# A decoder of six stages on one core: zeroing and loading moved into the first attentions, and an expert stage whose products are added in pairs on GpSimd

## The chip, the cores and the metric

The kernel runs on one core of one Trainium2 chip. The core has TensorE (matmuls, called PE in the rows, its weight loads PEld), VectorE (DVE), ScalarE (ACT), GpSimd (POOL) and SyncE (SP), which issues most DMAs; GpSimd issues the rest. The metric is the device time of one execution in microseconds (us); the number compared is the median of several runs.

## The reference

Two decoder layers over x of 64 batches x 128 positions x 128 features, all in float32. Each layer adds three blocks to x, each fed with a layer norm of x:

```
x = x + linear_attention(ln(x))          # a0: elu+1 features, causal, 16 heads of 8
x = x + cross_attention(ln(x), ctx)      # c0: softmax over 120 context rows
x = x + experts(ln(x))                   # f0: 8 heads of 16 dims, 16 experts, top 2
x = x + rotary_attention(ln(x))          # a1: softmax, 16 heads
x = x + weighted_cross_attention(ln(x))  # c1: log abundance added to the scores
x = x + mixture(rms_norm(ln(x)))         # f1: 8 experts, top 2, gated
```

The block f0, which most of the change is about:

```
h = ln(x) @ Wm + bm;  t = h.reshape(tokens * 8, 16)
w = softmax(t @ expert_emb);  topw, topi = top_k(w, 2)
hmid = gelu(einsum('td,edi->tei', t, W1) + b1)       # 16 experts, 64 hidden
eo = einsum('tei,eio->teo', hmid, W2) + b2
out = sum of topw * eo[topi], reshaped to x, @ Wo + bo
```

## The kernel before, in words

x stays in SBUF (x_sb, 4.2 MB) for the whole run. One stage follows the other, each in a block of its own, with a barrier of all engines between blocks; inside a block every engine runs its own list of instructions, in the order written, held only by semaphores. The stages are a0, c0, f0, a1, c1, f1. Ahead of them stands `setup_constants` (L1729 to L1751: small constants on GpSimd, and on SyncE four DMAs for x and one for `abundance`), and ahead of a0 and again ahead of a1 stands `setup_stacks` (L1756 to L1787), a block that zeroes the tiles into which attention places its heads: `k_stack`, `q_hi`, `k_blocks` on GpSimd, `q_blocks` on VectorE. In the first of these SyncE also waits for all of x.

An attention (`attention_phase`) works through 32 steps of two batches. SyncE first issues the weights (L381 on), VectorE takes the statistics (L571), ScalarE the root (L455), VectorE normalises (L583), TensorE transposes and projects, ScalarE copies (L519, in a1 L516), and the high and low parts of the queries and keys travel by DMA into the zeroed tiles (L282 to L307 and others), from which TensorE takes its scores (L872). a1 also turns its weights on VectorE before its first step (`set_up`, L607 to L628) and sends two turned biases back through a DMA (L394).

f0 (`experts_phase`) works through 16 steps of four batches (512 tokens), in three overlapping steps t, M = t-1 and O = t-2. `run_steps` writes steps 0 to 2 out, loops over two at a time, and writes out 15 to 17. In each step every engine passes 32 pairs n; what it does besides the experts is written with the n at which it stands. The expert work of M is TensorE's `first_layer` (two hidden matmuls a pair, L1306), ScalarE's Gelu (L1119), TensorE's `second_layer` (L1314) at n % 4 of 1 and 2, for the unit before, and VectorE's `weigh` (L1174), which multiplies the experts' outputs with the routing weights `spread`: two products `prod` a unit, eight units, numbered so that units 2k and 2k+1 are the two halves of the experts for the same heads. `combine` (L1323) sums products over experts with a matmul into the one PSUM bank `misc`; before, the even unit's and the odd unit's products go in one behind the other (start, then stop), in four calls a step. The routing of t runs beside it: `take_h` (L1184, L1186), `route_logits` (L1343), `choose_top` and `key_first` (L1190 to L1196), tanh and two squares on ScalarE, `root_of` (L1210, a reciprocal of 128x512, and L1212), `mark_first`, `top_second`, `key_second`, `share_of`, `mark_chosen` (L1199 to L1233), `transpose_chosen`, and `wT` (L1282), which SyncE writes to DRAM and reads back 16-fold as `spread`. `combT` (L1256), `project_out` (L1351) and `add_y` (L1239) finish O. The single bank `misc` is what all of these share, so their order is fixed by the n at which they stand.

## Time and profile before

| | us |
|---|---|
| median of 3 timed runs (3156.8 to 3175.9) | 3169.3 |
| the profiled execution | 3133.3 |
| its span | 3131.6 |
| start to the first statistics of a0 | 28.1 |
| f0, from the first hidden matmul to the last addition | 838.4 to 1525.9 |
| a1's first transposed input taken | 1554.4 |
| busy: PE, DVE, ACT, POOL | 2752.7, 2191.2, 1730.5, 1161.7 |

A busy share is an average over stages with different bounds; what a change in f0 is worth is read inside a step of f0. In the rows, the first number of a line in order of time is its start in us from the span's start, the second its length; behind the operation stand out<-in, the shape and the count, and in brackets the idle time of the engine ahead of it and what ended it. Records of TensorE overlap, so the distance between starts is what a group costs. An fp32 matmul leaves two records. The stage's prefix stands ahead of a tile's name without its digit: a_ is a0 or a1, f_ is f0 or f1; f_w_raw is w1_raw, part of which serves as `den` and `inv`.

### The profile page before, as it was taken

The numbers are of one execution on the slowest core, as the hardware profiler recorded it, in microseconds if no ns is written. First come the engines' busy times: TensorE is split into PE (matmuls) and PEld (weight loads), VectorE is DVE, ScalarE is ACT, GpSimd is POOL, SyncE is SP. The second block draws the span as 40 slices with busy tenths as digits, with TensorE's granted clock in tenths as the row PEclk, the third lists the DMA queues.
The fourth block names the chain that finished last, engine by engine and source line by source line (L and its number), as shares of the span: only waits on it lengthen the run. The fifth ranks groups of instructions, "written<-read, shape, count | busy, mean of one in ns | idle before, by whom it ended". The sixth has DMA issues, their size and how long they took to land. (4 is left out here: it accounts for less than half of the span.)

```text
span 3131.6 us, 73549 instructions
## 1 busy us (share of the span) xinstructions
PE 2752.7 (88%) x21344; PEld 1644.4 (53%) x21344; DVE 2191.2 (70%) x5403; ACT 1730.5 (55%) x3579; POOL 1161.7 (37%) x2002
## 2 busy tenths in 40 slices
PE   4989799999398888988488989979999599999997
PEld 2555455555122222222155555545556388888886
DVE  5888677776667777777477767757777566666664
ACT  2444356665278888888456656646666333333332
POOL 4455466665101010100277767746667300000000
PEclk9999899999599999999789899989999899999999
DMA  4555355554465566655277777735555300000001
GB/s 100 80 76 79 65 100 97 94 97 75 85 122 114 115 124 134 130 119 118 37 83 77 77 76 80 84 65 97 98 95 99 79 1 1 0 0 0 0 0 54
DMA packets 220713, 237.16 MB, mean 76 GB/s; under 512 B 138317, under 2 KB 185423, under 8 KB 216243
## 3 DMA queue, kind: packets, MB, share of 16 engines
q1 hardware_dynamic: 165811, 152.95, 29.0%
q0 software_dynamic: 54784, 82.76, 16.4%
q8 instruction: 59, 0.97, 0.1%
q14 instruction: 59, 0.48, 0.1%
HBM read 84.65 MB, written 8.39 MB: 30 GB/s over the span
## 5 line engine op out<-in xcount | busy, mean ns | idle before, releaser
L1119 ACT ACTIVATE f_act_out<-f_hid 128x512 f32<-128x512 f32 x1024 | 530.1, 612 | 118.8 <-PE f_hid L1306 117.9
L529 ACT ACTIVATE c_probs<-c_bank 120x512 f32<-120x512 f32 x512 | 298.8, 599 | 218.1 <-PE c_bank L872 210.4
L689 DVE TENSOR_REDUCE c_negmax<-c_bank 128x4 f32<-128x480 f32 x512 | 333.1, 653 | 96.3 <-PE c_bank L860 85.8
L1512 ACT ACTIVATE f_silu<-f_bank 128x512 f32<-128x512 f32 x256 | 151.6, 598 | 350.9 <-PE f_bank L1639 350.7
L1174 DVE SCALAR_TENSOR_TENSOR f_prod<-f_exp,f_b,f_spread 128x512 f32<-128x512 f32 x256 | 187.3, 744 | 170.0 <-PE f_exp L1314 150.7
L872 PE MATMUL a_bank<-stacks_q_blocks,stacks_k_stack 96*128 96x512 f32 (+1 forms) x512 | 270.9, 530 | 23.4 <-DMA stacks_q_blocks<-a_q_parts 14.4
L1314 PE MATMUL f_exp<-f_act_out,f_w 128*32 128x512 f32 x2048 | 279.0, 617 | 8.5 <-DVE f_prod L1174 7.5
L1306 PE MATMUL f_hid<-f_h_stack,f_w 50*128 50x512 f32 x1024 | 235.6, 487 | 45.8 <-ACT f_act_out L1119 44.3
L1609 DVE TENSOR_TENSOR f_h<-f_bank,f_silu 128x512 f32<-128x512 f32 x256 | 174.0, 689 | 129.0 <-ACT f_silu L1512 73.1
L1306 PEld LDWEIGHTS f_hid<-f_h_stack,f_w 50*128 50x128 f32 x1024 | 92.1, 187 | 322.8 <-ACT f_act_out L1119 281.8
L1646 PEld LDWEIGHTS f_bank<-f_wd,f_h 128*128 128x128 f32 x2048 | 248.0, 191 | 9.9
L1646 PE MATMUL f_bank<-f_wd,f_h 128*128 128x128 f32 x2048 | 248.8, 275 | 0.0
L860 PE MATMUL c_bank<-stacks_k_blocks,stacks_q_hi 128*128 128x480 f32 x512 | 230.0, 452 | 12.4 <-DMA stacks_k_blocks<-c_k_parts 10.5
L872 PE MATMUL c_bank<-stacks_q_blocks,stacks_k_stack 97*120 97x512 f32 x512 | 239.3, 467 | 0.8 <-ACT c_probs L529 0.5
L884 PE MATMUL c_bank<-c_probs,c_v_ext 120*32 120x128 f32 x4096 | 217.2, 285 | 7.9 <-ACT c_outT L467 1.1
L689 DVE TENSOR_REDUCE a_negmax<-a_bank 128x4 f32<-128x512 f32 x256 | 172.7, 681 | 72.0 <-PE a_bank L860 71.2
L884 PE MATMUL a_bank<-a_probs,a_v_ext 128*32 128x128 f32 x4096 | 217.8, 289 | 4.4 <-POOL a_v_ext L436 3.6
L1471 POOL TENSOR_TENSOR x_sb<-x_sb,f_xn 128x512 f32 (+1 forms) x16 | 22.5, 1408 | 535.0 <-DVE f_xn L1537 523.8
L297 POOL DMA_DIRECT2D stacks_q_blocks<-c_q_parts x256 | 141.2, 558 | 198.4 <-PE c_bank L872 196.9
L1637 PE MATMUL f_bank<-f_x_hi,f_w_hi 128*128 128x512 f32 x512 | 212.2, 414 | 0.0
L290 POOL DMA_DIRECT2D stacks_q_blocks<-a_q_parts x256 | 147.5, 582 | 149.6 <-PE a_bank L872 132.1
L529 ACT ACTIVATE a_probs<-a_bank 128x512 f32<-128x512 f32 x256 | 147.3, 594 | 99.0 <-PE a_bank L872 98.3
(239 smaller groups left out, 5906.6 us busy)
## 6 DMA issues: line engine op xcount, KB each, us to landing
f_spread<-f_scratch SPq DMA_DIRECT2D x256, 256.0 KB, 8.2
stacks_k_stack<-c_k_parts POOLq DMA_DIRECT2D x192, 120.0 KB, 4.6
stacks_q_blocks<-c_q_parts POOLq DMA_DIRECT2D x512, 32.0 KB, 2.6
stacks_q_blocks<-a_q_parts SPq DMA_DIRECT2D x384, 32.0 KB
stacks_q_blocks<-a_q_parts POOLq DMA_DIRECT2D x384, 32.0 KB, 3.6
stacks_k_stack<-a_k_parts POOLq DMA_DIRECT2D x96, 128.0 KB, 5.0
f_h_stack<-f_h_parts SPq DMA_DIRECT2D x96, 128.0 KB, 13.9
stacks_q_hi<-c_q_parts SPq DMA_DIRECT2D x64, 128.0 KB
```

The costliest lines, as they stand in the source:

```text
L529: act.activation(probs[:keys, n, :], scoreT_ps[n % 2][:keys, :], ACT.Exp, scale=scale).then_inc(probs_ready, 1)
L689: dve.tensor_reduce(out=negmax[:, B.ring, :].rearrange("p (j q) -> p j q", j=4)[:, :, g * G + b], in_=score_ps[n % 2][:, 0:4 * keys].rearr ...
L860: pe.matmul(score_ps[n % 2][:, 0:4 * keys], head(q_hi[B.ring][:], g, b, SEQ), heads4(k_blocks[B.ring][:], g, b, keys), start=True, stop=Tr ...
L872: pe.matmul(scoreT_ps[n % 2][:keys, :], head(k_stack[C.ring][0:rows], g, b, keys), heads4(q_blocks[C.ring][0:rows], g, b, SEQ), start=True ...
L884: pe.matmul(out_ps[32 * j:32 * j + 32, g * SEQ:(g + 1) * SEQ], v_ext[:keys, s.ring, b, 4 * g + j, :], probs[:keys, n, j * SEQ:(j + 1) * SE ...
L1119: act.activation(act_out[:, k % 16, :], hid_ps[:, k % HID_BANKS, :], ACT.Gelu).then_inc(act_ready, 1)
L1174: dve.scalar_tensor_tensor(out=prod[:, u % 4, g, :], in0=exp_ps[:, g, :], scalar=b2[:, half:half + 1], in1=spread[s.ring][:, 4 * jj + 2 * ...
L1306: pe.matmul(hid_ps[:, (2 * n + g) % HID_BANKS, :], w1[at:at + ROWS, 128 * c:128 * c + 128], h_stack[s.ring][at:at + ROWS, row, :], start=T ...
L1314: pe.matmul(exp_ps[32 * i:32 * i + 32, g, :], w2[:, 4 * half + i, :], act_out[:, (8 * u + 2 * i + g) % 16, :], start=True, stop=True, tile ...
L1609: dve.tensor_tensor(h[:, n % 4, :], u_ps[n % 2][:], silu[:, n % 2, :], ALU.mult).then_inc(h_ready, 1)
L1637: pe.matmul(ps[:], w_hi[:, col:col + 128], x_h, start=True, stop=False)
L1646: last = pe.matmul(y_ps[e % 2][:, b * EMB:(b + 1) * EMB], h[:, 2 * (e % 2) + c, b * SEQ:(b + 1) * SEQ], wd[:, e, c, :], start=(c == 0), st ...
```

## The change

`setup_stacks` keeps only its tiles; the zeroing is the first thing that GpSimd and VectorE do inside a0 and a1 (argument `fresh`), and what writes or sends into those tiles for the first time waits for the semaphores `zeroed` and `blocks_zeroed`. x and `abundance` are issued by SyncE inside a0, behind a0's five weight loads; VectorE waits for the first quarter of x before its first step and for the rest in step 2. In f0 GpSimd adds the product of the even unit to that of the odd one (`add_halves`, two additions of 128x512 for each of four pairs of units), and `combine` takes the sum, in two calls a step where there were four, each matmul complete by itself. `route_logits` stands at n = 3, ahead of the older step's combination, where it stood at n = 7 behind it; the rest of the routing and of the finishing moves with it.

```diff
+                if x_dram:
+                    n = BATCH // 4
+                    for part in range(4):
+                        sp.dma_start(x_sb[:, part * n:(part + 1) * n, :], ...).then_inc(x_rest if part else x_quarter, 16)
+                    sp.dma_start(const["abundance"][:CTX, :], x_dram["abundance"]).then_inc(x_rest, 16)
+                if fresh:
+                    sp.wait_ge(zeroed, 8)
+                    sp.wait_ge(blocks_zeroed, 2)
...
+                if fresh:
+                    for r in range(2):
+                        dve.memset(raw_words(q_blocks[r][:]), 0.0).then_inc(blocks_zeroed, 1)
+                if x_dram:
+                    dve.wait_ge(x_quarter, 16)
                 run_steps(dve, step)
...
+                def add_halves(s, pair):
+                    even, odd = (2 * pair) % 4, (2 * pair + 1) % 4
+                    for g in range(2):
+                        pool.wait_ge(prod_ready, s.count(2 * UNITS, 4 * pair + 3 + g))
+                        pool.tensor_tensor(prod[:, odd, g, :], prod[:, even, g, :], prod[:, odd, g, :], ALU.add).then_inc(pair_sum, 1)
...
-                def combine(s, part, half):
-                    pe.wait_ge(prod_ready, s.count(2 * UNITS, 8 * part + 2 * half + 6))
-                    for u in (4 * part + half, 4 * part + half + 2):
+                def combine(s, part):
+                    pe.wait_ge(pair_sum, s.count(8, 4 * part + 4))
+                    for pair in (2 * part, 2 * part + 1):
...
-                            pe.matmul(..., prod[:, u % 4, g, :], start=(half == 0), stop=(half == 1),
+                            pe.matmul(..., prod[:, (2 * pair + 1) % 4, g, :], start=True, stop=True,
```

What stands at which pair n of a step, before and after:

| engine, work | before | after |
|---|---|---|
| TensorE: logits, rest of O's combination, project_out | 7; 0 and 4; 13 | 3; 7; 11 |
| TensorE: transpose_chosen, M's first combination | 23; 17 and 20 | 20; 24 |
| TensorE: next input transposed, projected | 26, 29 | 27, 31 |
| VectorE: take_h, choose_top and key_first | 30 of the step before, 8 | 0, 4 |
| VectorE: combT; root_of, mark_first, top_second | 5; 12, 12, 13 | 8; 8, 9, 12 |
| VectorE: add_y, key_second, share_of, mark_chosen | 15, 16, 17, 20 | 12, 13, 14, 17 |
| VectorE: normalise next, wT, combA | 24, 24, 21 | 20, 21, 25 |
| ScalarE: tanh, square, square | 10, 14, 15 | 6, 11, 12 |

VectorE's reciprocal and the products around it stand so in a written-out step of f0 before (f_prod is a product of `weigh`):

```order
L1174 SCALAR_TENSOR_TENSOR f_prod<-f_exp,f_b,f_spread 128x512 x2
L1210 RECIPROCAL f_w_raw<-f_w_raw 128x512
L1212 SCALAR_TENSOR_TENSOR f_expd<-f_expd,f_w_raw 128x512
L1199 TENSOR_TENSOR f_first<-f_keyed,f_top 128x512
L1201 SCALAR_TENSOR_TENSOR f_shifted<-f_first,f_shifted 128x512
L1204 TENSOR_REDUCE f_top<-f_shifted 128x32
L1205 TENSOR_TENSOR f_second<-f_shifted,f_top 128x512
L1174 SCALAR_TENSOR_TENSOR f_prod<-f_exp,f_b,f_spread 128x512 x2
```

and so after the change, where the line numbers have moved (L1174 is now L1223):

```order
L1223 SCALAR_TENSOR_TENSOR f_prod<-f_exp,f_b,f_spread 128x512 x2
L1307 TENSOR_TENSOR f_combT<-f_misc,f_combA 128x512
L1259 RECIPROCAL f_w_raw<-f_w_raw 128x512
L1261 SCALAR_TENSOR_TENSOR f_expd<-f_expd,f_w_raw 128x512
L1248 TENSOR_TENSOR f_first<-f_keyed,f_top 128x512
L1250 SCALAR_TENSOR_TENSOR f_shifted<-f_first,f_shifted 128x512
L1223 SCALAR_TENSOR_TENSOR f_prod<-f_exp,f_b,f_spread 128x512 x2
L1253 TENSOR_REDUCE f_top<-f_shifted 128x32
L1254 TENSOR_TENSOR f_second<-f_shifted,f_top 128x512
L1288 TENSOR_TENSOR x_sb<-f_misc,x_sb 128x512
L1270 TENSOR_TENSOR f_keyed<-f_second,f_rank 128x512
L1271 TENSOR_REDUCE f_top<-f_keyed 128x32
```

The combination of both accumulators, combT, has come between a product and the reciprocal, and top_second behind the next products, with add_y and key_second.

GpSimd's whole list of one written-out step before:

```order
L1069 TENSOR_TENSOR f_h_parts<-f_hT,f_h_parts 128x512
L1072 TENSOR_TENSOR x_sb<-x_sb,f_bo 128x512
L1078 TENSOR_SCALAR f_w_raw<-f_expd 128x512
L1083 TENSOR_TENSOR f_expd<-f_expd,f_top 128x512
L1069 TENSOR_TENSOR f_h_parts<-f_hT,f_h_parts 128x512
```

and after:

```order
L1108 TENSOR_TENSOR f_h_parts<-f_hT,f_h_parts 128x512
L1100 TENSOR_TENSOR f_prod<-f_prod 128x512 x2
L1115 TENSOR_SCALAR f_w_raw<-f_expd 128x512
L1100 TENSOR_TENSOR f_prod<-f_prod 128x512 x2
L1122 TENSOR_TENSOR f_expd<-f_expd,f_top 128x512
L1100 TENSOR_TENSOR f_prod<-f_prod 128x512 x2
L1127 TENSOR_TENSOR x_sb<-x_sb,f_bo 128x512
L1100 TENSOR_TENSOR f_prod<-f_prod 128x512 x2
```

Four pairs of additions (L1100) have come in: units 6 and 7 of O first, then units 0 to 5 of M, and the bias (L1127) has moved behind the share step (L1122).

## Rows read from the trace of the kernel before

**Rows 1.** The page, its first line.

```profile
span 3131.6 us, 73549 instructions
```

**Rows 2.** Stretches of f0: length, busy per engine (records), clock, DMA share, GB/s.

```profile
884.00:1480.40 596.40, 536.60 (x3496) 167.27 (x3495) 428.69 (x610) 482.86 (x939) 58.52 (x56) 0.98 0.63 123
1097.30:1140.50 43.20, 39.06 (x252) 12.05 (x252) 30.86 (x45) 34.46 (x67) 4.30 (x5) 0.96 0.62 121
1140.50:1182.60 42.10, 37.57 (x252) 11.84 (x252) 30.71 (x45) 34.50 (x67) 4.06 (x5) 1.00 0.63 125
1122.00:1123.00 1.00, 1.00 (x8) 0.09 (x8) 0.97 (x2) 0.00 (x0) 0.00 (x0) 0.50 0.00 0
```

**Rows 3.** Groups, 884 to 1480.4: count | busy, mean ns | idle before, releaser.

```profile
L1119 ACT ACTIVATE f_act_out<-f_hid 128x512 f32<-128x512 f32 x897 | 464.8, 612 | 92.6 <-PE f_hid L1306 91.9
```

**Rows 4.** Order of time, TensorE, one step: start, length, instruction, [idle, releaser].

```profile
1146.05 1.06 PE L1323 MATMUL f_misc<-f_prod,f_gather 128*32 128x512 f32 x8 [0.28 <-DVE f_prod L1174]
1147.05 0.50 PE L1306 MATMUL f_hid<-f_h_stack,f_w 50*128 50x512 f32 x2
1147.47 1.07 PE L1314 MATMUL f_exp<-f_act_out,f_w 128*32 128x512 f32 x8
...
1163.74 1.07 PE L1314 MATMUL f_exp<-f_act_out,f_w 128*32 128x512 f32 x8 [0.59 <-DVE f_prod L1174]
```

**Rows 5.** Order of time, VectorE, the same step.

```profile
1155.89 3.34 DVE L1210 RECIPROCAL f_w_raw<-f_w_raw 128x512 f32<-128x512 f32 x1
...
1162.94 1.41 DVE L1174 SCALAR_TENSOR_TENSOR f_prod<-f_exp,f_b,f_spread 128x512 f32<-128x512 f32 x2 [0.20 <-DVE f_second L1205]
```

**Rows 6.** Order of time, GpSimd, the same step.

```profile
1140.34 1.28 POOL L1069 TENSOR_TENSOR f_h_parts<-f_hT,f_h_parts 128x512 fp32r<-128x512 f32 x1 [15.01 <-DVE f_h_parts L1186]
1141.58 1.28 POOL L1072 TENSOR_TENSOR x_sb<-x_sb,f_bo 128x512 f32 x1
```

**Rows 7.** Order of time, 829 to 832, GpSimd and VectorE.

```profile
829.81 1.37 POOL L1083 TENSOR_TENSOR f_expd<-f_expd,f_top 128x512 f32<-128x512 f32 x1 [9.59 <-DVE f_top L1218]
830.31 1.42 DVE L1231 TENSOR_TENSOR f_chosen<-f_first,f_second 128x512 f32<-128x512 f32 x1
```

**Rows 8.** Line 1231: records, least, median and most ns.

```profile
L1231 DVE TENSOR_TENSOR f_chosen<-f_first,f_second x16: 691/691/1420, 830.3 to 1468.3; 128x512 f32<-128x512 f32 x16
```

**Rows 9.** Order of time, the kernel's start.

```profile
1.00 9.94 SPq L1734 DMA_DIRECT2D x_sb<-in_x  x4
...
15.04 0.95 POOL L1776 MEMSET stacks_k_stack<- 128x1024 f32 x1 [12.99 <-POOLq L1729]
...
28.07 0.48 DVE L571 BATCH_NORM_STATS2 a_stats<-x_sb 128x6 f32<-128x128 f32 x2
...
32.62 0.38 ACT L519 ACTIVATE a_lnT<-a_bank 128x256 f32<-128x256 f32 x1 [3.02 <-DMA a_bo<-in_a_bo]
...
36.38 3.05 SPq L290 DMA_DIRECT2D stacks_q_blocks<-a_q_parts  x4
...
48.05 1.22 PE L872 MATMUL a_bank<-stacks_q_blocks,stacks_k_stack 96*128 96x512 f32 x2 [5.53 <-DMA stacks_q_blocks<-a_q_parts]
```

**Rows 10.** Stretch 12 to 16 of the start, columns as in rows 2.

```profile
12.00:16.00 4.00, 0.00 (x0) 0.00 (x0) 0.03 (x1) 0.00 (x0) 0.95 (x2) 1.00 1.05 289
```

**Rows 11.** Order of time, from f0 to a1.

```profile
1525.19 0.69 DVE L1239 TENSOR_TENSOR x_sb<-f_misc,x_sb 128x512 f32<-128x512 f32 x1 [1.76 <-PE f_misc L1351]
1527.24 0.95 POOL L1776 MEMSET stacks_k_stack<- 128x1024 f32 x1 [60.79 <-POOLq L62]
...
1528.16 3.47 DVE L1786 MEMSET stacks_q_blocks<- 128x4096 f32 x1 [2.28 <-PEq L62]
...
1544.90 0.20 DVE L607 TENSOR_SCALAR a_query_f<-const_ident 128x64 f32<-128x64 f32 x1 [2.47 <-DMA a_bv<-in_a_bv]
...
1554.42 0.45 ACT L516 ACTIVATE a_lnT<-a_bank 128x128 f32<-128x128 f32 x2 [12.63 <-DMA a_bk<-a_rot_b]
```

More of the change, by code:

```diff
@@ L109, with attention_phase @@
 }
-def attention_phase(nc, kind, tag, x_sb, const, stacks, dram):
+def attention_phase(nc, kind, tag, x_sb, const, stacks, dram, fresh, x_dram=None):
     cross = kind in ("cross", "weighted")
@@ L502, in group_q @@
                 def group_q(t):
+                    if fresh and t.static and t.off == 0:
+                        act.wait_ge(zeroed, 8)
                     act.wait_ge(q_in[t.ring], t.half(16 * 4, 1))
@@ L672, in group_keys @@
                 def group_keys(B):
+                    if fresh and B.static and B.off == 0:
+                        dve.wait_ge(zeroed, 8)
                     wait_landed(dve, "key_parts", B, 1)
@@ L707, in step @@
                 def step(t):
+                    if x_dram and t.static and t.off == 2:
+                        dve.wait_ge(x_rest, 64)
                     if t.static and t.off == -3 and linear:
@@ L1727, in setup_constants @@
         ("zero", [128, 1]), ("abundance", [128, BATCH]))}
[L1728 removed]
+    made = ctx.enter_context(nc.semaphore("made"))
     with nc.Block() as block:
[L1730 to L1735 removed]
         @block.gpsimd
```

219 lines of the change are left out of this document (107 added, 112 removed).

## The prediction

> **What bounds the kernel now.** I read the page first, then a table of stretches with the busy time of each engine, then the groups and the order of time inside one step of the stage f0, and last the two places where a stage begins. The span is 3131.6 us [rows 1]. The change touches three places: the start of the kernel, the passage from f0 to a1, and the 680 us of f0 itself.
>
> In f0 a step of four batches takes 42.6 us on average: 14 whole steps lie between 884.0 and 1480.4. They come in two kinds, 42.1 us at a granted clock of 1.00 and 43.2 us at 0.96. In the first kind TensorE is busy for 37.6 us, ScalarE for 34.5, VectorE for 30.7, GpSimd for 4.1 [rows 2]. So TensorE is the bound, with some 4.5 us of stalls in a step. ScalarE waits for TensorE's hidden layers 92 us over 14 steps (6.6 a step) [rows 3]. TensorE's wait for a product of VectorE before 1163.74 shows where its deepest stall ends: VectorE had been at its routing steps since the reciprocal of 3.34 us at 1155.89, and made the product only at 1162.94 [rows 4, 5].
>
> **What f0 gains on TensorE.** A combination (eight matmul records of L1323) holds TensorE from 1146.05 to 1147.05, 1.0 us, and here it had waited 0.28 us more for its product [rows 4]. A step has four, and will have two, since GpSimd adds the products of the even and the odd unit first. That takes 2.0 us from 37.6: 35.6 us of work in a step.
>
> **What f0 pays.** Eight additions of 128x512 go to GpSimd. Its tensor_tensor of that shape took 1.28 us, and the next began 1.24 us behind [rows 6], so 8 x 1.24 = 9.9 us on an engine with 4.1 us of work: no bound by itself. The price is in VectorE's order, which I walked through from the rows, with 0.43 us for a pair of hidden matmuls (1147.05 to 1147.47) and 1.0 us for a second-layer group, 0.72 us for an elementwise VectorE step of 0.69, 0.7 us for a product (two took 1.41) [rows 4, 5].
> - Pair 7 to pair 13. After the one combination of the older step VectorE runs combT, the reciprocal, the root, two marking steps and a product: 0.1 + 0.7 + 3.4 + 0.6 + 1.4 + 0.8 = 7.0 to 7.3 us. TensorE has six hidden pairs, two second-layer groups and the projection out: 5.7 us. Stall 1.5 us. ScalarE idles there too, since its squares wait for the root.
> - Pair 17. Between the products of units 1 and 2 VectorE has top_second, add_y and key_second, 3.5 us; the second layer of unit 3 comes some 1.4 us too early, and its other half 0.2.
> - Pair 20. The transposes of the chosen weights wait for mark_chosen: 0.5 us.
> That is 3.6 us, so the step would be 35.6 + 3.6 = 39.2 us.
>
> **Two engines at one door.** The trace has one collision of the kind that the additions will make often. At 829.81 GpSimd began a tensor_tensor while VectorE ran another; VectorE's next one, two operands from SBUF, took 1.42 us, against 0.69 for the median of the same line, and ended 0.55 us behind GpSimd's [rows 7, 8]. So one waits for the other to end. Products are spared, as one input of theirs is in PSUM. In my walk three collisions lie on the chain that TensorE waits for: the pair of additions of units 0 and 1 against top_second or key_second (0.65 to 1.25 us), GpSimd's share step against mark_chosen (0.45 us), and the additions of units 2 and 3 against the normalisation of the next input, which stands ahead of wT, for which the combination at pair 24 now waits (0.9 us of stall). Together 2.0 to 2.6 us, with which the step is 35.6 + 3.6 + 2.1 = 41.3 us.
>
> The Trainium skill, "SBUF — State Buffer", Who interferes with whom, says that a VectorE instruction with two SBUF inputs contends with a GpSimd instruction that reads SBUF, and the later one blocks until the first is done. The one collision here agrees with it, and it speaks against this change; without that rule the step would be the 39.2 us above.
>
>
> The clock: in every second step it falls, and those steps are 1.1 us longer; between 1122 and 1123 it stood at 0.50, the lower level of 1.2 GHz, right behind that step's deep stall [rows 2]. The new stall at pair 17 is as deep, so I add half of 1.1: 41.8 us against 42.6, 0.8 us a step, 11 us over 14 steps. The first step with combinations loses one (1 us, more at a lower clock) and the last full one two and their waits (2.5 us); the tail pays for the last addition what it saves: 3.5 us. **f0: -15 us.** Bounds: without contention and with the clock full 42.6 - 39.2 = 3.4 a step, 51 us in all; if each of my three collisions costs the whole pair of additions and the clock falls in each step, the step is about 43.5, +10 us.
>
> The moved logits, the tanh at pair 6 and the later h I cost at nothing: h is read from PSUM right behind its projection and is ready 0.8 us into the step, the logits come 3.7 us into it. The spread transfers start about 2 us earlier relative to the next step than now, as wT is made earlier.
>
> **The start.** Now SyncE issues x from 1.00 to 10.94 and abundance behind it, and only when this block is left, at 15.04, does GpSimd zero, until 27.5; a0's first statistics start at 28.07, its first high parts are sent at 36.38, the first scores run at 48.05, and what they wait for is these transfers [rows 9]. With both inside a0, that block begins at about 2.5. Five weight loads of 0.45 us go ahead of x on SyncE, so x starts at 4.9, and its first quarter lands at about 12 (an estimate: 1.05 MB at the 289 GB/s of [rows 10] are 3.6 us, the weights ahead of it 1.1, and some 2 for the way); VectorE's own zeroing, 2 x 3.5 [rows 11] with a gap of 0.8, ends at 11.3. Statistics at 12: 16 us earlier. From there to the high parts it took 8.3 us, of which some 2 were ScalarE's wait for weights, which are now long there: its 3.02 us of idle time ended with them [rows 9]: q_parts at 18. GpSimd has zeroed by 15 and filled v_ext by 17. SyncE is through with abundance at 4.9 + 13.6 = 18.5, and takes the high parts then; 17.9 us earlier. But x moves at 289 GB/s with all DMA engines busy [rows 10], 4.2 MB in 14.5 us, so until about 23, and the stacks' transfers share them. So I take 17 us; lower bound 13 (everything from 36.38 to 48.05 begins only at 23), upper 18. **Start: -17 us.**
>
> **f0 to a1.** f0's last addition ends at 1525.9, zeroing starts at 1527.24, VectorE's at 1528.16; a1's set-up on VectorE starts at 1544.90, where the weights' landing ends its wait, and lnT is taken at 1554.42 [rows 11]. Afterwards a1's block starts at 1527.2. VectorE zeroes first (7.8 us, to 1536), does its first statistics (2.4 us), and finds the weights there: set-up at 1538.4, for 6.2 us (now 6.75, 0.6 of it a wait), then the rotated biases travel 2.7 us: lnT at 1547.3. **a1: -7 us.** Bounds 5 and 8. What is late next is VectorE's zeroing, no longer the block; GpSimd's 12.4 + 2 us end at 1542, before its first transfer is due at about 1551.
>
> **Sum.** -15 - 17 - 7 = -39 us. The profiled execution took 3133.3 us (3131.6 and 1.7 around it) and would take 3094. The three timed runs have a median of 3169.3, 36 us above it, and I take off the same 39: **3130 us**.
>
> **Rivals.**
> - No contention on the chain, or the additions fall into gaps (28%): f0 gains 3.3 x 14 + 3.5 = 50, in all -74: 3095. For it: one collision alone is in the trace, and my order of events is off by a few tenths everywhere. Against it: [rows 7, 8].
> - f0 gains nothing, the stalls eat all of it, and only the two beginnings are won (16%): -24, 3145. For it: ScalarE and VectorE both wait in the step as it is.
> - x hides the early start (6%): the stacks' transfers queue behind x on SyncE's queue, and a0 gains 5 in place of 17: 3142. For it: the 289 GB/s at a full DMA share. Against: x is in by about 23.
> - Slower (5%): GpSimd's additions in back-to-back pairs of 2.5 us hold VectorE each time (key_first, top_second, the normalisation), 7.5 us on the chain: 39.2 + 7.5 = 46.7 us a step, +57 in f0, minus 27 elsewhere: 3199. It decides from a step of 44.5 us on. Against it: only one of the four pairs stands beside two operations of two SBUF inputs.
> My own case has the remaining 45%, with its own range 3110 to 3145. A measurement of this kernel tells about 0.5% (16 us) from no change. Faster by more than that: all of the first two, nearly all of the third, half of the fourth: 0.88. Within: 0.07. Slower: 0.05. The range 3080 to 3158 reaches past the second case (runs of one kernel lie 10 us either side of their median) and over the third and fourth.
>
> **What would show it.** After: first a0 statistics at about 12, first scores at 30 to 31; a1's lnT 21 us behind f0's last addition in place of 28.5; two groups of combination a step with 1.0 us each; f0 steps of 41 to 42; VectorE operations of two SBUF inputs (L1254 or L1270, L1278) with spans over 1 us beside GpSimd's L1100; a VectorE reciprocal still ahead of TensorE's longest stall. Wrong would be: steps under 40 us (contention not on the chain), or above 42.6; a first score later than 35; a fall of the clock outside the stretch behind pair 17.

## The result, and the profile after

The changed kernel takes 3114.4 us (median of 4 runs, 3098.1 to 3131.1), the kernel before in the same comparison 3163.1 (4 runs): a ratio of 0.987, 95% interval 0.9825 to 0.9915, some 41 us less (27 to 55; the two medians lie 49 us apart, inside that interval). A second comparison on another chip gave 0.984 (0.980 to 0.988; 6 runs of the changed kernel). The forecast was 39 us less, 3130 us. The total came out nearly as forecast, but two of its three terms did not: f0 gained 27.6 us in place of 15, the start 8 to 12 in place of 17. That these two errors offset each other is luck. This section and the experiments are about them.

The first line of the page after, which answers [rows 1]:

```profile
span 3096.7 us, 73144 instructions
```

The span is 34.9 us shorter. For f0, the stretches of [rows 2] again: columns are length, then busy time of TensorE, weight load, VectorE, ScalarE and GpSimd with their records, granted clock, DMA share, GB/s. First 14 whole steps, then a single one, then 3 us from the middle of it.

```profile
876.20:1447.60 571.40, 517.08 (x3273) 165.76 (x3272) 468.75 (x611) 479.72 (x938) 207.48 (x168) 0.94 0.65 129
1079.80:1120.70 40.90, 36.59 (x236) 11.69 (x235) 33.81 (x44) 34.26 (x68) 14.79 (x12) 0.96 0.66 128
1097.00:1100.00 3.00, 3.00 (x14) 0.49 (x10) 2.75 (x5) 2.13 (x5) 2.36 (x2) 0.50 0.93 113
```

A step takes 571.4 / 14 = 40.8 us in place of 42.6. TensorE is busy 36.9 us of it (before: 536.60 / 14 = 38.3) and idle 3.9 (before 4.3). GpSimd's work rose from 4.2 to 14.8 us a step, VectorE's from 30.6 to 33.5, though VectorE got no new instruction. The clock is at 0.94 instead of 0.98, and there is no step at 1.00 any more: each has a stretch like the 3 us at 0.50, and two of the 14 have one of 10 and of 14 us.

The order of time on TensorE in the step from 1079.8, as in [rows 4]: start, length, instruction, idle time before it and its releaser. Line numbers are those of the changed kernel (L1355 is the hidden layer, L1363 the second layer, L1372 the combination, L1406 the transposes of the chosen weights).

```profile
1087.87 1.07 PE L1372 MATMUL f_misc<-f_prod,f_gather 128*32 128x512 f32 x8
...
1095.14 0.50 PE L1355 MATMUL f_hid<-f_h_stack,f_w 50*128 50x512 f32 x2 [1.16 <-ACT f_act_out L1166]
1096.30 1.49 PE L1363 MATMUL f_exp<-f_act_out,f_w 128*32 128x512 f32 x8 [0.67 <-DVE f_prod L1223]
...
1101.51 0.49 PE L1355 MATMUL f_hid<-f_h_stack,f_w 50*128 50x512 f32 x2 [0.48 <-ACT f_act_out L1166]
...
1105.74 0.66 PE L1406 MATMUL f_misc<-const_ident,f_chosen 128*128 128x128 f32 x4 [0.66 <-DVE f_chosen L1282]
...
1111.26 1.07 PE L1372 MATMUL f_misc<-f_prod,f_gather 128*32 128x512 f32 x8 [1.34 <-DVE f_wT L1327]
```

There are two combinations. The reciprocal (L1259) and the order behind it still make the deepest wait, 1.16 + 0.67 us at pair 13; behind it the clock falls, and the second-layer group takes 1.49 us instead of 1.07. Pair 17 has 0.5 us left, the transposes wait 0.66, and the second combination waits 1.34 us for wT. What VectorE and GpSimd did there, as in [rows 5, 6]:

```profile
1089.87 3.34 DVE L1259 RECIPROCAL f_w_raw<-f_w_raw 128x512 f32<-128x512 f32 x1
...
1103.04 1.20 DVE L1278 TENSOR_TENSOR f_second<-f_keyed,f_top 128x512 f32<-128x512 f32 x1
1104.27 0.69 DVE L1280 TENSOR_TENSOR f_chosen<-f_first,f_second 128x512 f32<-128x512 f32 x1
...
1106.92 3.61 DVE L1189 TENSOR_SCALAR f_xn<-x_sb,f_mv,f_rstd 128x128 f32 x4
1110.45 0.68 DVE L1327 COPY f_wT<-f_misc 128x512 f32<-128x512 f32 x1
```

```profile
1096.33 3.03 POOL L1100 TENSOR_TENSOR f_prod<-f_prod 128x512 f32<-128x512 f32 x2 [7.85 <-DVE f_prod L1223]
1102.63 1.06 POOL L1122 TENSOR_TENSOR f_expd<-f_expd,f_top 128x512 f32<-128x512 f32 x1 [3.27 <-DVE f_top L1267]
1106.42 2.53 POOL L1100 TENSOR_TENSOR f_prod<-f_prod 128x512 f32<-128x512 f32 x2 [2.74 <-DVE f_prod L1223]
1108.92 1.27 POOL L1127 TENSOR_TENSOR x_sb<-x_sb,f_bo 128x512 f32 x1
```

The copy of wT (L1327) stands behind the normalisation (L1189), whose four pieces took 3.61 us beside GpSimd's additions and x_bias (1106.42 to 1110.2). L1278 took 1.20 us beside L1122. But L1280, whose counterpart was the one that took 1.42 in [rows 7, 8], is back at 0.69. And the first pair of additions took 3.03 us for 2.5: here GpSimd waited, not VectorE. The groups of the 14 steps say how often (records | busy us, mean ns | idle before):

```profile
L1166 ACT ACTIVATE f_act_out<-f_hid 128x512 f32<-128x512 f32 x896 | 462.0, 610 | 72.3 <-PE f_hid L1355 70.8
...
L1189 DVE TENSOR_SCALAR f_xn<-x_sb,f_mv,f_rstd 128x128 f32 (+1 forms) x52 | 45.8, 940 | 0.0
...
L1278 DVE TENSOR_TENSOR f_second<-f_keyed,f_top 128x512 f32<-128x512 f32 x14 | 16.8, 1200 | 0.0
...
L1270 DVE TENSOR_TENSOR f_keyed<-f_second,f_rank 128x512 f32<-128x512 f32 x14 | 13.0, 926 | 0.0
...
L1254 DVE TENSOR_TENSOR f_second<-f_shifted,f_top 128x512 f32<-128x512 f32 x14 | 9.7, 692 | 0.5
```

Before, the 52 records of the normalisation (L1142) took 14.5 us, and L1278's counterpart (L1229) 0.68 each:

```profile
L1142 DVE TENSOR_SCALAR f_xn<-x_sb,f_mv,f_rstd 128x128 f32 (+1 forms) x52 | 14.5, 341 | 0.1
...
L1229 DVE TENSOR_TENSOR f_second<-f_keyed,f_top 128x512 f32<-128x512 f32 x14 | 9.5, 680 | 0.0
```
So of VectorE's 2.9 us more a step the normalisation has 2.2 and L1278 0.5; L1270 has 0.2, and L1254 was never lengthened. ScalarE's wait for hidden layers fell from 92.6 us [rows 3] to 72.3.

The start, as in [rows 9], and the passage from f0 to a1, as in [rows 11]:

```profile
2.34 0.95 POOL L422 MEMSET stacks_k_stack<- 128x1024 f32 x1 [0.29 <-POOLq L1768]
...
4.87 10.17 SPq L405 DMA_DIRECT2D x_sb<-in_x  x4
...
12.13 0.48 DVE L596 BATCH_NORM_STATS2 a_stats<-x_sb 128x6 f32<-128x128 f32 x2
...
19.60 3.09 SPq L292 DMA_DIRECT2D stacks_q_blocks<-a_q_parts  x4
...
32.71 1.22 PE L906 MATMUL a_bank<-stacks_q_blocks,stacks_k_stack 96*128 96x512 f32 x2 [6.98 <-DMA stacks_q_blocks<-a_q_parts]
```

```profile
1490.99 0.69 DVE L1288 TENSOR_TENSOR x_sb<-f_misc,x_sb 128x512 f32<-128x512 f32 x1 [1.96 <-PE f_misc L1396]
...
1493.04 0.95 POOL L422 MEMSET stacks_k_stack<- 128x1024 f32 x1 [6.03 <-POOLq L62]
...
1493.96 3.47 DVE L777 MEMSET stacks_q_blocks<- 128x4096 f32 x1 [2.29 <-PEq L62]
...
1513.28 0.45 ACT L541 ACTIVATE a_lnT<-a_bank 128x128 f32<-128x128 f32 x2 [10.27 <-DMA a_bk<-a_rot_b]
```

First statistics at 12.1, SyncE's first transfer of high parts at 19.6, first scores at 32.7: 15.3 us earlier. The first lnT of a1 comes 22.3 us behind f0's last addition instead of 29.2, which is the 7 us of the forecast. But f0 begins only 6.6 us earlier than before (831.8 against 838.4 us).

### The profile page after: what moved, and what is told of

It is laid out like the page before. It is cut to its first block and busy times, and to the rows that moved or that the text cites. A ratio compares the mean times of both kernels' runs of the same rounds, so it can differ in the third digit from the quotient of the medians.

```text
span 3096.7 us, 73144 instructions
## 1 busy us (share of the span) xinstructions
PE 2740.2 (88%) x21088; PEld 1650.7 (53%) x21088; DVE 2241.6 (72%) x5403; ACT 1728.8 (56%) x3579; POOL 1332.1 (43%) x2130
## 3 DMA queue, kind: packets, MB, share of 16 engines
q1 hardware_dynamic: 165811, 152.95, 29.1%
## 5 line engine op out<-in xcount | busy, mean ns | idle before, releaser
L1363 PE MATMUL f_exp<-f_act_out,f_w 128*32 128x512 f32 x2048 | 295.7, 652 | 15.0 <-DVE f_prod L1223 12.1
L1100 POOL TENSOR_TENSOR f_prod<-f_prod 128x512 f32<-128x512 f32 x128 | 170.2, 1341 | 261.7 <-DVE f_prod L1223 259.3
L1355 PEld LDWEIGHTS f_hid<-f_h_stack,f_w 50*128 50x128 f32 x1024 | 94.6, 194 | 328.0 <-ACT f_act_out L1166 315.6
L1355 PE MATMUL f_hid<-f_h_stack,f_w 50*128 50x512 f32 x1024 | 237.1, 496 | 28.3 <-ACT f_act_out L1166 28.3
L1223 DVE SCALAR_TENSOR_TENSOR f_prod<-f_exp,f_b,f_spread 128x512 f32<-128x512 f32 x256 | 185.3, 741 | 98.5 <-PE f_exp L1363 89.2
## 6 DMA issues: line engine op xcount, KB each, us to landing
f_h_stack<-f_h_parts SPq DMA_DIRECT2D x96, 128.0 KB, 13.7
```

Source lines behind the costliest of these rows:

```text
L1223: dve.scalar_tensor_tensor(out=prod[:, u % 4, g, :], in0=exp_ps[:, g, :], scalar=b2[:, half:half + 1], in1=spread[s.ring][:, 4 * jj + 2 * ...
L1355: pe.matmul(hid_ps[:, (2 * n + g) % HID_BANKS, :], w1[at:at + ROWS, 128 * c:128 * c + 128], h_stack[s.ring][at:at + ROWS, row, :], start=T ...
L1363: pe.matmul(exp_ps[32 * i:32 * i + 32, g, :], w2[:, 4 * half + i, :], act_out[:, (8 * u + 2 * i + g) % 16, :], start=True, stop=True, tile ...
```

## The experiments

In every one the steps of f0 are read from the traces in the same way. The table gathers them: step length, TensorE's busy and idle time in it and the mean clock (all from the row of the 14 steps between the second and the sixteenth), the start of the first scores, the start of f0, and a1 from its first to its last attended tile (VectorE's records of it).

| kernel | step | busy | idle | clock | first scores | f0 begins | a1 |
|---|---|---|---|---|---|---|---|
| before | 42.6 | 38.3 | 4.3 | 0.98 | 48.1 | 838.4 | 463 |
| start_only | 42.6 | 38.3 | 4.3 | 0.98 | 31.7 | 830.0 | 479 |
| f0_only | 41.0 | 37.5 | 3.5 | 0.93 | 48.0 | 842.8 | 479 |
| after | 40.8 | 36.9 | 3.9 | 0.94 | 32.7 | 831.8 | 463 |
| changed_again | 41.0 | 37.4 | 3.6 | 0.93 | 31.4 | 829.7 | 484 |
| twice | 42.8 | 39.2 | 3.6 | 0.93 | 30.7 | 827.5 | 479 |
| sliver | 39.8 | 37.0 | 2.8 | 0.94 | 31.9 | 832.7 | 487 |
| order_alone | 41.6 | 39.1 | 2.5 | 0.93 | 31.5 | 832.2 | 498 |
| norm_late | 40.4 | 37.7 | 2.7 | 0.92 | 31.8 | 834.4 | 473 |
| norm_timed | 40.5 | 37.8 | 2.7 | 0.92 | 30.5 | 835.8 | 474 |
| share_late | 40.4 | 37.6 | 2.8 | 0.92 | 32.5 | 828.9 | 460 |
| root_first | 42.0 | 37.5 | 4.5 | 0.92 | 31.8 | 828.7 | 480 |
| products_ahead | 42.3 | 38.3 | 4.0 | 0.90 | 32.1 | 828.5 | 478 |
| x_late | 40.7 | 37.0 | 3.7 | 0.94 | 38.0 | 831.8 | 466 |

**1. One half of the change each.** start_only is the changed kernel with `experts_phase` of before:

```diff
-                def add_halves(s, pair):
...
-                        if n == 3 and live(t):
-                            route_logits(t)
+                        if n == 7 and live(t):
+                            route_logits(t, O)
```

> The changed kernel with the first expert stage of before: only the zeroing and the loading inside the first attentions are kept. Theory A (the two parts add up, and of the 15.3 us that the first scores come earlier only 6.6 reach the expert stage, because TensorE's clock fell once in a0's step 4, 13.0 us against 9.6, and stayed at half speed some 8 us longer in the opening of c0, both set off by where the waits of that execution fell): the first scores at 32 to 33 us in this trace, between the f0 stage and a1 22.3 instead of 29.2 us, f0's steps at 42.6, and 10 to 22 us below the kernel before, a ratio of 0.993 to 0.997. Theory B (the early start is worth its full 15 us, and the 8.7 us lost before f0 belong to that one execution): the first step of f0 is 12 to 15 us earlier than before and the whole is 20 to 25 us shorter. Theory C (the loads of x beside the opening weights cost a0 its gain for good): the last attended tile of a0 no more than 8 us earlier.

f0_only is the reverse, the changed `experts_phase` with all else as before:

```diff
-                if x_dram:
-                    dve.wait_ge(x_quarter, 16)
...
+    zeroed = Semaphores(nc, ctx, tag)("zeroed")
+    with nc.Block() as block:
```

> The kernel before with only the first expert stage changed (halves added by GpSimd, logits ahead of the combination). Theory A (the f0 stage gains by itself what its two traces showed, 14 steps from 42.6 to 40.8 us and 2.5 us at its edges): 25 to 30 us below the kernel before, ratio 0.990 to 0.992, steps of 40.8 us. Theory B (the forecast's account, with GpSimd and VectorE colliding on TensorE's path): steps of 41.8 us, 11 to 15 us below, ratio 0.995 to 0.9965. Theory C (half of the gain in f0 came of the granted clock of that one execution): steps above 41.5 us and a mean granted clock below 0.94 in the stage.

Measured: start_only 0.994 (0.991 to 0.997), f0_only 0.991 (0.988 to 0.994). The product, 0.985, is the whole change's ratio: the parts add up. In f0_only the step is 41.0 us, so f0's gain is its own; its clock was below 0.94, as theory C said, but its steps were not above 41.5 us. In start_only the steps are exactly those of before, the first scores come at 31.7 and f0 begins at 830.0. The table shows the same in every kernel: without the early start f0 begins at 838.4 and 842.8, with it (x_late left aside) at 827.5 to 835.8, mean 830.9. So 16 us at the first scores are 8 us at f0 against the one trace and 12 against the other, 10 in the mean. Theory A's sizes were right. Theory B's 12 to 15 us at f0 were not seen in this trace (8.4 against before), nor was theory C: a0's last attended tile came 9.2 us earlier. Theory A's explanation, the clock, has this for it. start_only in the middle of a0, then before at the same steps:

```profile
208.00:224.00 16.00, 14.71 (x96) 8.59 (x96) 7.97 (x21) 4.54 (x14) 6.86 (x15) 0.57 0.42 64
```

```profile
224.00:240.00 16.00, 14.37 (x161) 8.84 (x161) 12.66 (x35) 7.17 (x21) 7.18 (x16) 1.00 0.49 66
```

In both TensorE had waited 2.6 us for GpSimd's values, at 209 and 225 us. In start_only the clock then stood near 0.50 (1.2 GHz) for most of 16 us, with 96 matmul records in them; in before it did not fall, and there are 161. But the a0 code of before and f0_only is the same, and f0_only's trace has falls in a0 which before's lacks. So what the chip gives differs between two executions of the same instructions. All the traces together say where the start's gain goes. At the 33rd of a0's 64 attended tiles the eleven kernels with the early start are still 10.9 to 15.9 us ahead of before (mean 13.7), at the last tile 4.5 to 12.8 (mean 9.0). Before is the only one of the 14 traces whose clock did not fall between those tiles of a0; the others have 7 to 20.5 us at half speed there. Against f0_only, which has 10 us of it and the start of before, the last tile is 13.2 us early and f0 11.9. So part of the shortfall is that before's own trace was a favourable one (3133.3 us, where the medians of that kernel are 3163.1 and 3169.3). Whether the early start itself draws more falls can't be told from two traces without it, and the timed runs don't decide it either: start_only's 18 us (9 to 28), less the 7 us between f0 and a1, leave 2 to 21 for the start.

**2. What the two combinations are worth.**

```diff
-                    for pair in (2 * part, 2 * part + 1):
+                    for again in range(2):
+                        for pair in (2 * part, 2 * part + 1):
...
+                                if again:
+                                    mm.then_inc(comb_mm, 1)
```

> The changed kernel with each of the two combinations of a step issued twice over (the second overwrites the first with the same values), which puts back TensorE's 2.0 us a step of the two combinations that the change took out, and nothing else. If TensorE's work is what a step is made of, as the forecast says: steps from 40.8 to 42.8 us, close to the 42.6 of the kernel before. Rival (the step is a chain through VectorE's reciprocal and normalisation, and TensorE has slack behind it): less than 1.0 us more a step, 41.0 to 41.8 us.

```profile
872.10:1471.20 599.10, 548.41 (x3495) 174.15 (x3495) 468.70 (x611) 480.57 (x938) 207.72 (x168) 0.93 0.62 123
```

599.1 / 14 = 42.8 us, 2.0 more than the changed kernel, as forecast; in the steps of both traces that have only the short fall of the clock it is 42.5 against 40.8. A microsecond of TensorE's work is, within some 15%, a microsecond of the step.

**3. What GpSimd's additions cost.**

```diff
-pool.tensor_tensor(prod[:, odd, g, :], prod[:, even, g, :], prod[:, odd, g, :], ALU.add)
+pool.tensor_tensor(prod[:, odd, g, 0:8], prod[:, even, g, 0:8], prod[:, odd, g, 0:8], ALU.add)
```

> The changed kernel with GpSimd's additions of the halves cut from 512 to 8 columns (504 of 512 columns of each sum are left out). It takes away nearly all of GpSimd's traffic and of its 21 us a step, and leaves TensorE's and VectorE's orders as they are. Forecast's account (contention costs 2.1 us a step on the path): steps fall from 40.8 to about 38.7 us. Rival (the contention falls beside the path, but for the normalisation of 3.6 us that TensorE's second combination waits 1.3 us for): steps at 39.5 us, that wait gone and normalisation back at 1.1 us. Second rival (TensorE's own work and its wait behind the reciprocal set the step): steps no lower than 40.4 us.

```profile
874.10:1431.50 557.40, 518.35 (x3273) 166.06 (x3272) 447.06 (x611) 477.80 (x938) 82.61 (x168) 0.94 0.67 132
```

```profile
L1189 DVE TENSOR_SCALAR f_xn<-x_sb,f_mv,f_rstd 128x128 f32 (+1 forms) x52 | 26.9, 580 | 0.0
...
L1278 DVE TENSOR_TENSOR f_second<-f_keyed,f_top 128x512 f32<-128x512 f32 x14 | 16.8, 1200 | 0.0
```

GpSimd's work falls from 14.8 to 5.9 us a step (the 21 us of the expectation are wrong). The wait at the second combination is gone and TensorE's idle time falls from 3.9 to 2.8 us. The step is 39.8 us in the mean, 39.3 and 39.6 in most, against the forecast's 39.2 without contention (39.7 with its clock term). So the additions' contention costs 1.0 us a step in the mean, half of what the forecast put down, and 1.3 to 1.4 if only steps with the short fall of the clock are compared (39.4 to 39.5 against 40.8); sliver's trace has four long falls and the changed kernel's two. VectorE's busy time is 31.9 us a step here, 33.5 in the changed kernel, 30.6 before: of the 1.6 us that the additions lengthen it by, 1.0 reaches the step. The other 1.3 are still there: L1278 takes 1.20 us beside GpSimd's share step, which is not new, and the normalisation 580 ns a piece beside x_bias, between the 341 of before and the 940 of the changed kernel. So sliver is not the step without any contention; TensorE's wait for the chosen weights, the one that L1278 can lengthen, is 0.2 us in it. The first rival of this run had this right, but for the normalisation. Both edits at once, order_alone:

> The changed kernel with both edits of the first two looks together: each combination issued twice, and GpSimd's additions cut to 8 of 512 columns (the rest of each sum is left out). So TensorE has the work of the kernel before, GpSimd next to none of the new work, and what is left of the change is the new order of the step. Sum of the measured parts: 40.8 + 2.0 - 1.1 = 41.7 us a step, and then the new order by itself gains 0.9 us on the 42.6 of the kernel before. Rival (the order gains nothing, and the wait behind the normalisation is covered by the repeated combination): 42.5 us or more. Rival (the parts overlap, both waits fold into one): 41.2 us or less.

It took 41.6 us (582.7 / 14), the sum of the parts. So the new order with the old amount of work gains 1.0 us a step, the two combinations 2.0, and GpSimd's additions take 1.0 to 1.2 back. In sliver and order_alone 504 of 512 columns of each sum are left out. Both have a single time, as have twice, norm_late, root_first and x_late, so of these only the steps are evidence.

**4. Removing waits.** First the one that GpSimd lengthens:

```diff
-                        if n == 20 and live(t.back(-1)):
-                            normalise(t.back(-1))
                         if n == 21 and live(t):
...
                             dve.tensor_copy(wT[:], misc[:]).then_inc(wT_ready, 1)
+                        if n == 21 and live(t.back(-1)):
+                            normalise(t.back(-1))
```

> The changed kernel with VectorE's normalisation of the next step put behind the copy of wT instead of ahead of it (both at pairs 20 to 21). Theory (the contention that counts is this one: the normalisation, stretched by GpSimd from 1.1 to 3.6 us, keeps wT from TensorE's second combination, 0.98 us a step at pair 24, and GpSimd's other collisions fall into slack): the wait at pair 24 gone, the step at 39.8 us (39.6 to 40.0). Rival (the wait only moves on: the products of pair 22 or the transposes of pair 27 are late by as much): step 40.5 us or more, with a new wait of 0.5 us or more behind pair 24. Rival (all of the 1.0 us that cutting GpSimd's columns gained came from the port or the banks throughout the step): 40.6 to 40.8 us.

The wait for wT is gone from the trace (idle 2.7 us), and no other took its place, yet the mean step fell by 0.4 us only. Two steps in a row, and the inside of the first:

```profile
1242.90:1285.40 42.50, 40.45 (x235) 12.62 (x234) 32.10 (x44) 34.20 (x68) 14.80 (x12) 0.84 0.63 123
1285.40:1324.80 39.40, 36.56 (x237) 11.82 (x236) 33.19 (x44) 34.41 (x68) 14.89 (x12) 0.96 0.67 133
1258.00:1272.00 14.00, 12.88 (x50) 3.15 (x51) 11.44 (x17) 8.95 (x19) 5.77 (x5) 0.52 0.14 19
```

One step is 39.4 us at a clock of 0.96, the other 42.5 at 0.84: in it the clock stood at half speed for 14 us, right behind the wait of pair 13, which begins as in the changed kernel, where such a stretch lasts 3 us in 12 of the 14 steps. The traces differ in this: the stretch is longer in 2, 5, 5 and 3 of the 14 steps of after, changed_again, f0_only and x_late, which share the changed code of f0, and in 6 here. Timed:

> The changed kernel with the normalisation behind wT, the same as in the earlier look at it, now timed. Theory 1 (the wait at pair 24 is worth its 1.0 us a step): 14 us below the changed kernel, ratio to the kernel before 0.979 to 0.982. Theory 2 (the clock takes most of it back, as the look's steps of 39.4 and 42.5 us in turn say): 0 to 6 us below the changed kernel, ratio 0.983 to 0.987, steps of 40.2 to 40.7 us in the mean, with both lengths in them again.

0.984 (0.980 to 0.988), beside 0.987 and 0.984 of the changed kernel. The interval holds both theories' ratios; the steps decide for theory 2, with 40.5 us in the mean and a longer stretch in 7 of 14. One more wait, with the normalisation as above and the shares behind the products of pair 15:

```diff
-                        if n == 14 and live(t):
+                        if n == 15 and live(t):
                             share_of(t)
```

> The changed kernel with the normalisation behind wT and share_of behind the products of pair 15 instead of ahead of them; the reciprocal, the squares and everything up to pair 14 as in the changed kernel. Theory 1 (each removed wait is TensorE's to keep): the wait at pair 17 (0.7 us) gone as well as the one at 24, idle 2.0 to 2.3 us a step, steps of 39.0 to 39.6 us, ratio to the kernel before 0.974 to 0.980. Theory 2 (what the waits give, TensorE's clock takes back: with the normalisation moved, the half-speed time between f0's second and sixteenth step rose from 65 to 96 us): idle down as above, half-speed time of 90 us or more, steps of 40.2 us or more, ratio 0.983 to 0.988, no better than the changed kernel.

Half of the steps take 39.6 to 40.0 us, most others 41.0 to 42.9, mean 40.4; the idle time is 2.8 where theory 1 wanted 2.3, the half-speed time 88 us where theory 2 wanted 90: near theory 2 for f0. The ratio, 0.981 (0.976 to 0.986), is the lowest of all and below theory 2's range, but its interval overlaps the changed kernel's. It can't be called better.

**5. The reciprocal earlier.** root_of is now the reciprocal alone, root_times its product; ScalarE's squares go from pairs 11 and 12 to 12 and 13.

```diff
+                        if n == 8 and live(t):
+                            root_of(t)
                         if n == 8 and live(O):
...
                         if n == 8 and live(t):
-                            root_of(t)
-                        if n == 9 and live(t):
+                            root_times(t)
+                        if n == 11 and live(t):
                             mark_first(t)
```

> The changed kernel with VectorE's reciprocal ahead of the addition of the combined halves (it was ready 0.8 us earlier), its product behind that addition, ScalarE's two squares one pair later (12 and 13 for 11 and 12) and mark_first behind the products of pair 10. Theory (TensorE's waits of pairs 13 and 17, 2.4 us a step, are ScalarE held at its square and VectorE's products held behind the reciprocal): 1.2 to 1.8 us of them go, step at 39.2 to 39.7 us. Rival (the chain to the chosen experts is pushed back by as much, and the transposes of pair 20 wait instead): step 40.6 us or more, with over 1 us of waiting at pair 20. Rival (TensorE waits as long for the projection at pair 11, since the sum of the halves is now 3.3 us later): 40.4 us or more with a new wait at pair 11.

```profile
1137.92 1.16 PE L1400 MATMUL f_misc<-f_wo,f_combT 128*128 128x128 f32 x8 [0.46 <-DVE f_combT L1311]
...
1143.68 0.49 PE L1359 MATMUL f_hid<-f_h_stack,f_w 50*128 50x512 f32 x2 [0.48 <-ACT f_act_out L1166]
1147.35 1.35 PE L1367 MATMUL f_exp<-f_act_out,f_w 128*32 128x512 f32 x8 [3.18 <-DVE f_prod L1223]
```

None of the three as it stood: the second rival's new wait at pair 11 is there, but with 0.4 us, and nothing waits at pair 20. The waits at pair 13 are gone, 3.18 us of wait stand at pair 17 in their place, for the product of pair 15. The idle time rose to 4.5 us and the step to 42.0. So I put those products ahead as well (on top of root_first and norm_late, and the projection at pair 12):

```diff
-                        if n == 12 and live(O):
+                        if n == 14 and live(O):
                             add_y(O)
-                        if n == 13 and live(t):
+                        if n == 15 and live(t):
                             key_second(t)
-                        if n == 14 and live(t):
+                        if n == 15 and live(t):
                             share_of(t)
```

> The changed kernel with: normalisation behind wT; the reciprocal ahead of the addition of the combined halves, its product behind; squares at pairs 12 and 13; the projection at pair 12; and VectorE's products of pairs 14 and 15 ahead of key_second and share_of, which in the run with only the reciprocal moved held them back, so that TensorE waited 3.16 us at pair 17. Theory (TensorE's waits at pairs 13, 17 and 24 are all VectorE's order): idle time of TensorE from 3.9 to under 1.0 us a step, steps of 37.6 to 38.4 us, and some 35 us below the changed kernel, ratio to the kernel before 0.972 to 0.979. Rival (VectorE is itself the bound between pairs 4 and 21, and only shifts the wait): idle of 2.5 us or more and steps of 40 us or more. Second rival (waits gone, but TensorE's clock falls as often as in the run with the normalisation moved, every second step, 3.1 us each): shortest steps under 38.5 us, their mean 39.5 us or more.

```profile
1146.39 1.69 PE L1367 MATMUL f_exp<-f_act_out,f_w 128*32 128x512 f32 x8 [1.54 <-DVE f_prod L1223]
...
1152.81 0.66 PE L1410 MATMUL f_misc<-const_ident,f_chosen 128*128 128x128 f32 x4 [1.69 <-DVE f_chosen L1284]
```

```profile
1140.92 1.34 DVE L1248 TENSOR_TENSOR f_first<-f_keyed,f_top 128x512 f32<-128x512 f32 x1
1142.30 1.65 DVE L1250 SCALAR_TENSOR_TENSOR f_shifted<-f_first,f_shifted 128x512 f32<-128x512 f32 x1
...
1150.60 1.43 DVE L1282 TENSOR_TENSOR f_chosen<-f_first,f_second 128x512 f32<-128x512 f32 x1
```

```profile
1140.43 2.97 POOL L1100 TENSOR_TENSOR f_prod<-f_prod 128x512 f32<-128x512 f32 x2 [5.82 <-DVE f_prod L1223]
1150.10 1.38 POOL L1122 TENSOR_TENSOR f_expd<-f_expd,f_top 128x512 f32<-128x512 f32 x1 [6.70 <-DVE f_top L1269]
```

The wait only moved to the transposes. VectorE is busy without a gap of over 0.2 us from pair 7 to pair 23, so TensorE, once it is not held at pair 13, overtakes it. Mark_first, a step that the changed kernel keeps clear of GpSimd's additions, now stands beside them and takes 1.34 and 1.65 us for 0.69 each; L1282, beside L1122, takes 1.43. Step 42.3 us, ratio 0.992 (0.988 to 0.995): worse than the changed kernel beside it (0.984). My first rival.

**6. x out of the way.**

```diff
+                load_x(0)
                 sp.dma_start(raw[:, 0, :] if scrambled else wq[:], dram["wq"]).then_inc(weights_in, 16)
...
+                    if x_dram and t.static and t.off in (-1, 0, 1):
+                        load_x(t.off + 2)
```

> The changed kernel with the first quarter of x issued ahead of a0's weights, and the other three quarters and abundance spread over SyncE's steps -1 to 1, instead of all ahead of its first placements. Theory (the first scores wait for SyncE, which is busy with x until 19.6 us, and the first statistics for the quarter behind five weights): first statistics at 9 to 10 us instead of 12.1, first placements at 16 to 17 instead of 19.6, first scores at 28 to 29.5 us instead of 31.7 +- 1, and f0 begins 2 to 4 us earlier unless clock falls hide it. Rival (the first scores wait for GpSimd's zeroing until 16.8 us and its placements behind that): first scores no earlier than 30.5 us. Rival (the later loads of x hold up the placements of steps 1 to 3): first scores early, but the first five steps of a0 longer by as much.

```profile
14.96 2.80 SPq L386 DMA_DIRECT2D x_sb<-in_x  x2
18.78 4.57 SPq L292 DMA_DIRECT2D stacks_q_blocks<-a_q_parts  x4
23.93 0.79 SPq L386 DMA_DIRECT2D x_sb<-in_x  x1
24.76 4.32 SPq L417 DMA_DIRECT2D const_abundance<-in_abundance  x1
29.27 2.85 SPq L299 DMA_DIRECT2D stacks_q_blocks<-a_q_parts  x4
```

The loads stood ahead of placements: SyncE runs ahead of the other engines, and reached its step 1 at 23.9 us. Its first group of four placements takes 4.6 us to issue behind two quarters of x (3.1 in the changed kernel), the second goes out at 29.3 instead of 22.9, behind x and abundance, and the first scores come at 38.0 us, 6 late. The gain at the front was 1 us (first statistics at 11.1, held by VectorE's own zeroing). It is near the second rival, but already the first scores were late, a step earlier than it said. What it says beyond that: f0 began at 831.8 us, as in the changed kernel. Of the 6 us at the first scores 3.6 were left at the ninth attended tile and 0.9 at f0, both against the mean of the eleven others.

**7. The same kernel again.**

> The changed kernel once more, unaltered, to be compared with the variant beside it and to see what differs between two profiled executions of the same instructions. Theory: f0's steps again 40.7 to 41.0 us, since every step of it had the same waits in three traces; the steps of a1 anywhere between 14.8 and 16.0 us, and the falls of TensorE's clock in a0 and the opening of c0 at other places than before. Rival: a1's steps again 14.8 us, so that the longer a1 of the other kernels (15.2 to 16.0) would be theirs.

f0's steps 41.0 us, as expected; a1's from 463 us to 484, mean clock of the span 0.936 and 0.927. a1 took 460 to 498 us in the fourteen traces, with no relation to the edits, more than any term of this change. A single run says nothing here about 10 us of the whole; the stages' own steps do.

## Why the prediction was right in sum and wrong in its terms

- **TensorE is the bound, and each combination is worth 1.0 us.** Right: twice puts back 2.0 us in the mean.
- **What f0 pays.** The step was to be 39.2 us without contention, and 39.7 with the term for the clock; sliver gave 39.8, with 39.3 and 39.6 as its usual steps, though it still has the collision of the share step. But its parts were not: pair 13 waits 1.7 us (forecast 1.5), pair 17 0.7 (1.6), pair 20 0.4 (0.5), averaged over the 14 steps.
- **Two engines at one door: the step that failed.** 2.1 us a step was put down; 1.0 was measured for the additions, and some 0.2 more may hang on the share step's collision, which sliver keeps. The normalisation's 0.9 us was right (0.98 at the second combination). The collision of the first additions with top_second or key_second, 0.65 to 1.25 us in the forecast, cost 0.2: they fell one after the other so that GpSimd's second addition waited (1.79 us). The share step's collision lengthened L1278 by 0.5 us as said, but 0.4 of wait at pair 20 is all that came of that and of the order, where the forecast had 0.5 for the order and 0.45 on top of it. The error was in which instructions meet; half a microsecond decides it, and a walk is not that exact. In these traces either engine is lengthened (GpSimd's addition to 1.79 us for 1.28, VectorE's marking steps to between 1.20 and 1.65 for 0.69), and so is the normalisation, which has one SBUF tensor as input. The rule of the Trainium skill ("SBUF — State Buffer", Who interferes with whom) on VectorE instructions with two SBUF inputs holds here for L1278 and in products_ahead for the marking steps.
- **The clock.** 0.5 us a step was added for a fall in each step instead of every second. It does fall in each step, though behind pair 13 and not pair 17. TensorE's busy time went from 38.3 to 36.9, 1.4 less where the combinations are 2.0: 0.6 us (1.1 and 1.2 in changed_again and f0_only, where it was 37.4 and 37.5).
- **f0: -15.** Measured 27.6 (from the first hidden matmul to the last addition, 686.8 to 659.2): 14 x 1.8 and 2.5 at the edges (forecast 3.5). The mis-sized term is the contention, 2.1 - 1.0 = 1.1 us a step too much, 15 us. The rest agrees only as a sum: in sliver TensorE is busy 37.0 us a step for the forecast's 36.1 (35.6 and 0.5 for the clock) and idle 2.8 for 3.6.
- **The start: -17.** The way to the first scores was right at each mark: statistics at 12.1 (12), q_parts at 19.0 (18), SyncE at 19.6 (18.5), x in at 22.1 (23), scores at 32.7 (30 to 31) and 30.5 to 32.5 in the others. The step that failed is the silent one, that what is won there arrives at f0 undiminished: 8 of 16 us did against before's trace, 12 against f0_only's. Some 5 of the 16 are lost in the second half of a0 against before, whose trace alone has no fall of the clock there. The cause of the rest is open, and the timed runs, 2 to 21 us for the start, don't exclude the forecast's 17.
- **f0 to a1: -7.** Right, 6.9 (22.3 for 29.2 us), and 22.3 to 22.4 us in each trace with the new set-up, 29.1 and 29.2 in the two without.
- **Sum.** 27.6 + 9.7 + 6.9 = 44 us by the traces, measured 41 (interval 27 to 55) and in the second comparison 50. The two errors, 12.6 us too little for f0 and some 7 too much for the start, cancel to within 6 us: the sum is right by luck as much as by its terms. The likeliest rival, no contention on the chain, is refuted by sliver, the second by f0's own gain, the third by the 13.7 us that are still there in the middle of a0; the fourth, slower, never came near its 44.5 us. Of the signs named, the first scores came at 32.7 for 30 to 31, the step of 40.8 is just under 41 to 42, and the falls of the clock stood behind pair 13 and not pair 17.

## What to carry to other kernels

Work moved off the bounding engine is worth its full time there (twice: 2.0 of 2.0 us), and the price is read in the order of the engine that feeds it: list which two-input VectorE instructions will stand beside GpSimd's new ones, and keep results that the bounding engine waits for (here wT) ahead of long ones that it does not. A wait removed is not yet time won: look what the next engine's gapless stretch allows, and what the clock does behind the waits that stay. A start made earlier is to be priced at the next stage boundary, not at its first result, and against more than one trace of the kernel before: the one trace may be a lucky one.

## What the runs showed of the hardware

- TensorE's clock took back about half of what waits gave: with 2.7 us of idle time a step (norm_late, norm_timed) for 3.5 to 3.9 (the four traces of the changed f0), the mean clock was 0.92 for 0.93 to 0.94 and busy time 37.7 to 37.8 us for 36.9 to 37.5; one execution mixes steps of 39.4 and 42.5 us of the same instructions, which differ by a half-speed stretch of 3 or of 14 us behind the same wait. What makes it long is open.
- The same code has falls at different places in different executions (a0 of before and of f0_only; a1 463 and 484 us in after and changed_again), and a1's spread alone is as large as that between runs of one kernel, 30 us.
- Where a GpSimd and a VectorE instruction of two SBUF inputs overlap, either can be the longer one: GpSimd's addition 1.79 us for 1.28 (one of the eight in each step), VectorE's marking steps 1.20 to 1.65 for 0.69. The normalisation, one SBUF tensor and two scalars a row, was lengthened most of all: 341 ns a piece before, 940 beside GpSimd's additions, 580 beside those of 8 columns and x_bias.
- On SyncE's queue, one quarter of x and abundance between two groups of placements made the second group 6.4 us late (29.3 for 22.9); issuing abundance alone took 4.3 us, from 24.76 on.
